# First attention of a cross-attention and experts kernel: score tiles regrouped as four, three and two, and the transpose of the maxima placed after two output jobs

## The chip, the cores and the metric

The kernel runs on one core of one Trainium2 chip. The metric is the device time of one execution in microseconds, lower is better.

## What is computed

The reference is two layers of cross-attention and feed-forward over x of shape (2, 1024, 256). The change touches only the first attention. There the 1024 rows of the layer-normed x of each of two batches are the queries, and the keys and values are the 77 rows of the context (some of them masked) and the same 1024 rows:

```python
x = x + _L0_xattn_ref(ctx_1024, _layernorm(x), mask, g1, b1, g2, b2, Wq, Wkv, Wout)
# in it: 16 heads of 64
q = ln_lat @ Wq                                  # ln_lat: the layer-normed x, 1024 rows a batch
kv = jnp.concatenate([xn, ln_lat], axis=1) @ Wkv # 77 context rows and the 1024 rows
weight = softmax(where(full_mask, q k^T * scale^2, -max))
out = einsum('bhln,bhnd->bhld', weight, v) ; return out @ Wout
```

So each head has 1024 queries a batch and 1024 + 77 keys. After it come a mixture of eight experts, a second attention with 16 heads of 16, and a quantised feed-forward.

## The kernel before

`attention_phase` is written by hand for each engine. It loops over 8 pairs of heads (`PAIRS`), and in each pair over 4 units (`UNITS`): a unit is 512 queries (`TB`) of one batch, so units 0 and 1 are batch 0 and units 2 and 3 are batch 1. That makes 32 units. In one unit TensorE works through the jobs of `unit_order(j)`, in the order of that list:

- `("s", t)`, nine of them (`NKT`): a tile of scores, 128 keys by 512 queries for both heads (the ninth has the 77 context keys). Eight matmuls (line 842): three products of high and low parts and one that adds the row of negated maxima `qm`. They go to one of two score buffers `sc`. ScalarE then takes the exponential (line 655, 657 for the ninth tile) into one of six buffers `probs`, and GpSimd adds the tile to the running sum `acc` (lines 602, 607).
- `("v", t)`, nine: the probabilities of tile t times the values, into `po` (line 850).
- Side jobs for the neighbouring units, which share three PSUM banks `side`, given out in turn (job number modulo 3): sixteen `max` jobs (line 801, one 128 by 512 product of queries by keys for the next unit; VectorE reduces it to a maximum, line 711), two `cmax` jobs over the context keys (line 806, reduced at line 714; after the second a further reduce gives `negmax`, line 719), one `turn` (line 811, a transpose of `negmax`; VectorE copies it to `maxrow`, line 725, and two DMAs of SyncE put it into `qm`, line 553), `q` and, in units 0 and 2, three `k` jobs (line 797, projections of queries and keys for a later unit; ScalarE takes the high part at line 631, VectorE the low part at line 747), one `sum` (line 819) and one `inv` (line 824) for the denominators of the unit before, and four `out` jobs (line 830, the output projection of the unit before; VectorE scales and adds into x, line 737).

The rule for a bank is in `bank_free`: before side job n TensorE waits until VectorE has finished the last job that used the same bank, which is job n-3. The kinds `max`, `cmax` and `out` come in pairs (`PAIRED`), and the first of a pair waits for the banks of both, so job n of a pair also waits for job n-2:

```python
bank_free(n)
if kind in PAIRED and i % 2 == 0:
    bank_free(n + 1)
```

The other waits that matter here: `turn` waits for `negmax_done`; `sum` waits until GpSimd has added all tiles of the unit before; score tile g waits for the exponential of tile g-2; and a unit begins with `pe.wait_ge(row_in, ...)`, the landing of its row of maxima. ScalarE, VectorE and SyncE run the same list of jobs in the same order, each the kinds that are its own. So the list in `unit_order` is what sets the order of the work on four engines.

Of the kernel before, what the change touches and what calls it, by code (L numbers as in the profile page):

```python
# [430 lines left out]
UNITS = 4  # L431
# [12 lines left out]
def unit_order(j):  # L444
    m = [("max", i) for i in range(16)]
    s, v = [("s", t) for t in range(NKT)], [("v", t) for t in range(NKT)]
    k = [[("k", i)] if j % 2 == 0 else [] for i in range(3)]
    out = [("out", i) for i in range(4)]
    first = [s[0], *m[0:2], s[1], *m[2:4], s[2], *m[4:6], *k[0], s[3], *m[6:8], s[4], *m[8:10], ("sum", 0), *v[0:4]]
    second = [("inv", 0), s[5], *m[10:12], s[6], *m[12:14], *k[1], s[7], *m[14:16], *v[4:7]]  # L450
    third = [("cmax", 0), ("cmax", 1), s[8], ("turn", 0), *out[0:2], *k[2], ("q", (j + 2) % UNITS), *out[2:4], *v[7:9]]
    return first + second + third


def attention_phase(nc, wraw, wrest, par_in, wout, mask, mask_cols, yh, yl, ctx_h, ctx_l, v_dram, x, ident):
    orders = [unit_order(j) for j in range(UNITS)]
    plan = [[job for job in order if job[0] in SIDE] for order in orders]
    flat = [job for unit in plan for job in unit]
# [1892 lines left out]
```

## Time and profile before

| | |
|---|---|
| runs | 1549.66, 1553.0 and 1561.32 us, median 1553.0 us |
| the profiled execution | 1564.55 us, its span in the trace 1562.8 us |
| PE busy in the span | 1339.6 us (86%) |
| DVE busy | 974.6 us (62%) |
| ACT busy | 676.9 us (43%) |
| POOL busy | 710.0 us (45%) |
| the 32 units of the first attention | from about 109 to about 1023 us |

PE is TensorE's matmuls, PEld its weight loads, DVE VectorE, ACT ScalarE, POOL GpSimd, SP SyncE. A row of the timeline has a start, a time from the start of the first to the end of the last instruction of a merged run, the engine, the line, the operation with what it writes and reads, the count, and in brackets the idle time in front of it with what ended it. Matmuls are pipelined, so the time between two starts says more than the time of one.

### The profile page before, as it was taken

How to read it: one execution, taken by the hardware profiler on the slowest of the kernel's cores; microseconds unless marked ns; L12 is line 12 of the kernel's file. 1: busy time of each engine (PE TensorE's matmuls, PEld its weight loads, DVE VectorE, ACT ScalarE, POOL GpSimd, SP SyncE). 2: the span in 40 equal slices, each digit the busy share in tenths (PEclk: the TensorE clock that was granted, in tenths of full speed). 3: DMA queues.
4: the chain of work that ended last, by engine and by line, in shares of the span. 5: the costliest groups of instructions: out<-in, count | busy, mean ns of one | idle time of the engine just before them, and what ended most of it. 6: DMA issues, size and time to landing. Idle time of an engine off the chain costs nothing. (4 is left out here: it accounts for less than half of the span.)

```text
span 1562.8 us, 24542 instructions
## 1 busy us (share of the span) xinstructions
PE 1339.6 (86%) x8338; PEld 830.5 (53%) x8349; DVE 974.6 (62%) x1751; ACT 676.9 (43%) x897; POOL 710.0 (45%) x323
## 2 busy tenths in 40 slices
PE   6969999999999999999999999979996767579208
PEld 4745555555555555555555555547665555468108
DVE  5265565556656656555656556563886598565984
ACT  5224343444443444343444344335554433347753
POOL 3416667577576675666675676632001322100000
PEclk9979999999999999999999999989997788889659
DMA  5420000000000000000000000032002000000001
GB/s 200 177 58 1 16 15 0 15 15 0 15 15 0 15 15 15 0 16 6 11 15 15 0 15 0 0 107 75 1 1 94 1 1 1 1 1 0 0 1 55
DMA packets 38122, 38.49 MB, mean 25 GB/s; under 512 B 2606, under 2 KB 34714, under 8 KB 38068
## 3 DMA queue, kind: packets, MB, share of 16 engines
q1 hardware_dynamic: 38068, 37.75, 7.3%
q8 instruction: 36, 0.59, 0.2%
q14 instruction: 18, 0.15, 0.0%
HBM read 26.49 MB, written 11.12 MB: 24 GB/s over the span
## 5 line engine op out<-in xcount | busy, mean ns | idle before, releaser
L607 POOL TENSOR_TENSOR att_acc<-att_acc,att_probs 128x1024 f32<-128x1024 f32 (+1 forms) x224 | 531.2, 2371 | 86.9 <-ACT att_probs L655 46.7
L711 DVE TENSOR_REDUCE att_mx<-att_side 128x1 f32<-128x512 f32 x528 | 339.0, 686 | 88.2 <-PE att_side L801 87.1
L655 ACT ACTIVATE att_probs<-att_sc 128x1024 f32<-128x1024 f32 x256 | 261.8, 1025 | 227.9 <-PE att_sc L842 219.6
L850 PE MATMUL att_po<-att_probs,att_v 128*64 128x512 f32 (+1 forms) x1152 | 268.5, 601 | 0.0
L602 POOL TENSOR_TENSOR att_acc<-att_probs 128x1024 f32<-128x1024 f32 x32 | 76.6, 2394 | 245.1 <-ACT att_probs L655 245.1
L850 PEld LDWEIGHTS att_po<-att_probs,att_v 128*64 128x64 f32 (+1 forms) x1152 | 74.2, 136 | 143.1 <-issue 133.2
L737 DVE SCALAR_TENSOR_TENSOR res_x<-att_side,att_o_inv,res_x 128x256 f32<-128x256 f32 x264 | 115.6, 479 | 35.6 <-PE att_side L830 25.3
L842 PE MATMUL att_sc<-att_qh,att_kh 64*128 64x512 f32 (+1 forms) x576 | 126.5, 434 | 7.0 <-ACT att_probs L655 2.8
L801 PE MATMUL att_side<-att_kh,att_qh 64*128 64x512 f32 x528 | 123.6, 463 | 6.6 <-DVE att_mx L711 5.4
L842 PE MATMUL att_sc<-att_qm,att_onesr 64*128 64x512 f32 (+1 forms) x576 | 115.1, 392 | 0.6 <-issue 0.6
L842 PE MATMUL att_sc<-att_qh,att_kl 64*128 64x512 f32 (+1 forms) x576 | 115.5, 396 | 0.0
L842 PE MATMUL att_sc<-att_ql,att_kh 64*128 64x512 f32 (+1 forms) x576 | 114.4, 392 | 0.0
L2256 PE MATMUL ffn_pm<-ffn_wt_h,res_yh 128*128 128x256 f32 x96 | 28.1, 292 | 66.1 <-DVE res_yl L2203 66.1
L657 ACT ACTIVATE att_probs<-att_sc,att_mcol 77x1024 f32<-77x1024 f32 x32 | 35.5, 1109 | 113.0 <-PE att_sc L842 113.0
L830 PE MATMUL att_side<-att_wop,att_o_raw 64*128 64x256 f32 x528 | 80.0, 398 | 5.2 <-DVE res_x L737 3.8
L842 PEld LDWEIGHTS att_sc<-att_qh,att_kh 64*128 64x128 f32 (+1 forms) x576 | 53.6, 181 | 55.2 <-issue 47.1
L801 PEld LDWEIGHTS att_side<-att_kh,att_qh 64*128 64x128 f32 x528 | 50.2, 186 | 59.7 <-DVE att_mx L711 52.2
L1549 POOL TENSOR_TENSOR nar_pr<-nar_pr,nar_tot 128x1232 f32<-128x1232 f32 x16 | 35.9, 2247 | 88.4 <-DVE nar_tot L1710 88.4
L797 PE MATMUL att_side<-res_yh,att_wh 128*128 128x512 f32 x136 | 62.7, 461 | 14.5 <-ACT att_wl L622 9.8
L1983 POOL PARTITION_ALL_REDUCE ffn_scale<-ffn_peak x5 | 2.1, 426 | 155.4 <-DVE ffn_peak L2120 123.3
L1147 ACT ACTIVATE moe_hidden<-moe_pup 128x512 bf16<-128x512 f32 (+1 forms) x96 | 50.0, 594 | 47.0 <-PE moe_pup L1384 47.0
L731 DVE RECIPROCAL att_o_inv<-att_side 128x8 f32<-128x8 f32 x33 | 6.9, 208 | 101.4 <-PE att_side L824 101.4
(314 smaller groups left out, 2444.8 us busy)
## 6 DMA issues: line engine op xcount, KB each, us to landing
v_scratch<-val_vs SPq DMA_DIRECT2D x16, 512.0 KB
att_v<-v_scratch SPq DMA_DIRECT2D x16, 512.0 KB
moe_raw<-w_upT SPq DMA_DIRECT2D x2, 1408.0 KB
res_x<-x SPq DMA_DIRECT2D x4, 512.0 KB, 6.7
moe_raw<-w_downT SPq DMA_DIRECT2D x2, 1024.0 KB, 6.4
out<-res_x SPq DMA_DIRECT2D x4, 512.0 KB, 2.9
att_qm<-att_maxrow SPq DMA_DIRECT2D x66, 2.0 KB
wv_raw<-L_xattn_Wkv SPq DMA_DIRECT2D x1, 1024.0 KB
```

The source lines that it names most:

```text
L602: nc.gpsimd.tensor_tensor(a[:, :, :], probs[(j * NKT) % PSLOTS][:, :, :], slot[:, :, :], ALU.add).then_inc(acc_done, 2)
L607: nc.gpsimd.tensor_tensor(a[0:rows, :, :], a[0:rows, :, :], slot[0:rows, :, :], ALU.add).then_inc(acc_done, 1)
L655: nc.scalar.activation(dst, src, ACT.Exp).then_inc(exp_done, 1)
L711: nc.vector.tensor_reduce(mx[:, 4 * head + tile, half:half + 1], bank[:, :], AX.X, ALU.max).then_inc(side_done, 1)
L737: last = nc.vector.scalar_tensor_tensor(out=x[:, tile + at, :], in0=bank[:, at * D:(at + 1) * D], scalar=o_inv[:, 4 * head + local + at:4 ...
L797: last = pe.matmul(bank[:, 0:w], wt[:, k, s, :], rhs, start=(m == 0), stop=(m == 5))
L801: last = pe.matmul(bank[:, :], qh[unit % 2][rows, tile * P:(tile + 1) * P], kh[kslot][rows, half * TB:(half + 1) * TB], start=True, stop=True)
L830: last = pe.matmul(bank[:, tile * D:(tile + 1) * D], o_raw[rows, local * P:(local + 1) * P], wop[rows, :], start=(tile == 0), stop=True, s ...
L842: last = pe.matmul(dst[0:rows, h, :], kk[rows_of[h], cols], qq[rows_of[h], :], start=(m == 0), stop=(m == 3))
L850: last = pe.matmul(po[rows_of[h], :], v[j // 2][0:rows, t, rows_of[h]], pr[0:rows, h, :], start=(t == 0), stop=(t == NKT - 1), skip_group_ ...
L1147: nc.scalar.activation(hidden[n % 2][0:HR[i], i, :], pup[i][0:HR[i], :], ACT.Relu).then_inc(relu_done, 1)
L1549: nc.gpsimd.tensor_tensor(p, p, tot[n % 2][:, :].unsqueeze(2).to_broadcast([P, H1, C]), ALU.mult).then_inc(norm_done, 1)
```

## The change

Only the list changes; it is one line longer, so every line of the kernel behind it has a number higher by one in the changed kernel.

```diff
-    first = [s[0], *m[0:2], s[1], *m[2:4], s[2], *m[4:6], *k[0], s[3], *m[6:8], s[4], *m[8:10], ("sum", 0), *v[0:4]]
-    second = [("inv", 0), s[5], *m[10:12], s[6], *m[12:14], *k[1], s[7], *m[14:16], *v[4:7]]
-    third = [("cmax", 0), ("cmax", 1), s[8], ("turn", 0), *out[0:2], *k[2], ("q", (j + 2) % UNITS), *out[2:4], *v[7:9]]
+    first = [s[0], *m[0:2], s[1], *m[2:4], s[2], *m[4:6], *k[0], s[3], *m[6:8], ("sum", 0), *v[0:3]]
+    second = [("inv", 0), s[4], *m[8:10], s[5], *m[10:12], *k[1], s[6], *m[12:14], *v[3:6]]
+    third = [s[7], *m[14:16], ("cmax", 0), ("cmax", 1), s[8], *out[0:2], *k[2], ("turn", 0), ("q", (j + 2) % UNITS),
+             *out[2:4], *v[6:9]]
```

The same jobs are done. Score tiles, maxima and values fall into parts of 5/10/4, 3/6/3 and 1/0/2 before, and of 4/8/3, 3/6/3 and 2/2/3 now. The first place is TensorE around the last maxima of unit 0. Before, in the order of its queue (sc, probs and side carry their buffer numbers):

```order
L801 MATMUL att_side0<-att_kh0,att_qh1 128x512
L801 MATMUL att_side1<-att_kh0,att_qh1 128x512
L850 MATMUL att_po<-att_probs4,att_v0 64x512 x2
L850 MATMUL att_po<-att_probs5,att_v0 64x512 x2
L919 REGISTER_ALU
L850 MATMUL att_po<-att_probs0,att_v0 64x512 x2
L882 REGISTER_ALU x2
L806 MATMUL att_side2<-att_kh0,att_qh1 128x78 x4
L806 MATMUL att_side0<-att_kh0,att_qh1 128x78 x4
```

The same place now:

```order
L851 MATMUL att_po<-att_probs5,att_v0 64x512 x2
L843 MATMUL att_sc1<-att_qh0,att_kh0 128x512 x2
L843 MATMUL att_sc1<-att_ql0,att_kh0 128x512 x2
L843 MATMUL att_sc1<-att_qh0,att_kl0 128x512 x2
L843 MATMUL att_sc1<-att_qm0,att_onesr 128x512 x2
L883 REGISTER_ALU x2
L802 MATMUL att_side0<-att_kh0,att_qh1 128x512
L802 MATMUL att_side1<-att_kh0,att_qh1 128x512
L883 REGISTER_ALU x2
L807 MATMUL att_side2<-att_kh0,att_qh1 128x78 x4
L807 MATMUL att_side0<-att_kh0,att_qh1 128x78 x4
```

The three tiles of values between the last two maxima and the context maxima have gone ahead of the score tile, and the second context job takes bank side0 directly behind the maximum that filled it. The second place is TensorE around the transpose in unit 1, which has no `k` job. Before:

```order
L811 MATMUL att_side1<-res_ident,att_negmax 8x128
L882 REGISTER_ALU x2
L911 REGISTER_ALU
L830 MATMUL att_side2<-att_wop,att_o_raw 128x256 x2
L830 MATMUL att_side0<-att_wop,att_o_raw 128x256 x2
L882 REGISTER_ALU
L797 MATMUL att_side1<-res_yh,att_wh 128x512
L797 MATMUL att_side1<-res_yl,att_wh 128x512
```

Now:

```order
L831 MATMUL att_side1<-att_wop,att_o_raw 128x256 x2
L831 MATMUL att_side2<-att_wop,att_o_raw 128x256 x2
L883 REGISTER_ALU
L811 REGISTER_ALU
L812 MATMUL att_side0<-res_ident,att_negmax 8x128
L883 REGISTER_ALU
L798 MATMUL att_side1<-res_yh,att_wh 128x512
L798 MATMUL att_side1<-res_yl,att_wh 128x512
```

The projection of the queries used the bank of the transpose before; now it uses the bank of the first of the two outputs, side1.

## Rows read from the trace of the kernel before

**Rows 1.** Busy time by engine of the 32 units, then granted clock, DMA share, GB/s
```profile
109.00:1023.00 914.00, 882.51 (x5562) 479.33 (x5564) 545.46 (x1036) 378.19 (x447) 607.79 (x256) 1.00 0.03 9
```

**Rows 2.** Groups by line, 109 to 1023 us: busy, mean ns, idle before and its releasers
```profile
L607 POOL TENSOR_TENSOR att_acc<-att_acc,att_probs 128x1024 f32<-128x1024 f32 (+1 forms) x224 | 531.2, 2371 | 86.9 <-ACT att_probs L655 46.7 <-ACT att_probs L657 27.0
L711 DVE TENSOR_REDUCE att_mx<-att_side 128x1 f32<-128x512 f32 x512 | 328.7, 686 | 86.1 <-PE att_side L801 85.0
L655 ACT ACTIVATE att_probs<-att_sc 128x1024 f32<-128x1024 f32 x256 | 261.8, 1025 | 227.9 <-PE att_sc L842 219.6
```

**Rows 3.** Waits of PE, 110 to 1030 us: total us, times, longest
```profile
PE att_side L811 <- DVE att_negmax L719: 6.5, 32, 0.2
PE att_side L819 <- DVE att_mx L711: 5.4, 31, 0.2
PE att_side L830 <- DVE res_x L737: 3.8, 16, 0.2
```

**Rows 4.** Timeline of PE in an even unit, 449 to 482 us
```profile
469.18 0.40 PE L801 MATMUL att_side<-att_kh,att_qh 64*128 64x512 f32 x2
469.51 2.80 PE L850 MATMUL att_po<-att_probs,att_v 128*64 128x512 f32 x12
472.24 0.65 PE L806 MATMUL att_side<-att_kh,att_qh 64*128 64x78 f32 x8
...
474.05 0.27 PE L811 MATMUL att_side<-res_ident,att_negmax 128*8 128x128 f32 x1 [0.21 <-DVE att_negmax L719]
474.34 1.22 PE L830 MATMUL att_side<-att_wop,att_o_raw 64*128 64x256 f32 x8
475.49 0.30 PE L797 MATMUL att_side<-ctx_h,att_wh 128*128 128x78 f32 x1
...
476.40 0.50 PE L797 MATMUL att_side<-res_yh,att_wh 128*128 128x512 f32 x1
...
477.98 1.14 PE L830 MATMUL att_side<-att_wop,att_o_raw 64*128 64x256 f32 x8
...
480.92 0.50 PE L842 MATMUL att_sc<-att_qh,att_kh 64*128 64x512 f32 x2
```

**Rows 5.** Timeline of DVE in the same unit
```profile
469.62 1.29 DVE L711 TENSOR_REDUCE att_mx<-att_side 128x1 f32<-128x512 f32 x2
472.91 0.87 DVE L714 TENSOR_REDUCE att_mx<-att_side 128x4 f32<-128x312 f32 x2 [2.01 <-PE att_side L806]
...
474.48 0.28 DVE L725 CAST att_maxrow<-att_side 8x128 fp32r<-8x128 f32 x1 [0.48 <-PE att_side L811]
475.48 1.85 DVE L737 SCALAR_TENSOR_TENSOR res_x<-att_side,att_o_inv,res_x 128x256 f32<-128x256 f32 x4 [0.72 <-PE att_side L830]
```

**Rows 6.** Timeline of PE ahead of the units, 89 to 105 us
```profile
90.47 0.49 PE L801 MATMUL att_side<-att_kh,att_qh 64*128 64x512 f32 x2 [1.12 <-DVE att_kl L747]
...
91.72 0.50 PE L801 MATMUL att_side<-att_kh,att_qh 64*128 64x512 f32 x2 [0.76 <-DVE att_mx L711]
...
102.16 1.08 PE L806 MATMUL att_side<-att_kh,att_qh 64*128 64x78 f32 x8 [0.78 <-DVE att_mx L711]
```

**Rows 7.** Timeline of PE in the odd unit behind it, 480 to 508 us
```profile
498.83 0.65 PE L806 MATMUL att_side<-att_kh,att_qh 64*128 64x78 f32 x8
...
501.02 1.23 PE L830 MATMUL att_side<-att_wop,att_o_raw 64*128 64x256 f32 x8
502.18 0.50 PE L797 MATMUL att_side<-res_yh,att_wh 128*128 128x512 f32 x1
...
504.07 1.21 PE L830 MATMUL att_side<-att_wop,att_o_raw 64*128 64x256 f32 x8 [0.24 <-DVE res_x L737]
```

**Rows 8.** DMA traffic, 474 to 481 us in 40 slices
```profile
GB/s 0 0 0 0 0 0 0 0 0 0 0 9 3 0 0 12 0 0 0 0 0 0 0 0 0 0 0 0 0 0 0 0 0 0 0 0 0 0 0 0
```

**Rows 9.** The one fall of the clock within the units, as in rows 1
```profile
681.20:688.20 7.00, 6.36 (x28) 4.20 (x25) 3.30 (x6) 3.07 (x3) 2.09 (x1) 0.52 0.05 13
```

**Rows 10.** Timeline of PE just ahead of that fall
```profile
680.36 0.51 PE L842 MATMUL att_sc<-att_qh,att_kh 64*128 64x512 f32 x2 [2.43 <-issue]
```

## The prediction

> **What bounds the kernel now.** I read the busy times of the stretch with the 32 units first. TensorE is busy for 882.51 of 914.00 us at full granted clock, VectorE for 545, GpSimd for 608, ScalarE for 378 [rows 1]. Busy matmuls alone do not prove the bound, so I read next who waits for whom by line: the reduces of VectorE and the exponentials of ScalarE were idle ahead of them almost only for TensorE (85.0 of 86.1 us, 219.6 of 227.9 us), and GpSimd for the exponentials [rows 2]. TensorE itself waits little: 6.5 us in 32 times for the negated maxima at the transpose, 5.4 us in 31 times at the `sum` job, 3.8 us in 16 times at an output job [rows 3]. So in these units the time is TensorE's queue, taken in order. No work is added or dropped, and what the change does to the time is what it does to the gaps in that queue: 914 us over 32 units are 28.6 us a unit, and 1 us of gap in each is 32 us.
>
> **The change part by part.**
>
> *Regrouping of scores, maxima and values.* All the same matmuls run. A score tile that leaves the first part joins a later one with its two maxima beside it, so the rhythm of one tile and two maxima stays, and so does the number of places where TensorE goes from maxima to another kind. I take 0 for the regrouping itself. What hides the rest: ScalarE needs 1.025 us a tile and GpSimd 8 adds of 2.37 us, 19 us of a unit of 28.6 us [rows 2], and their tiles now come more evenly. If that cover failed, the `sum` job would wait for GpSimd; the adds of the unit before have the whole first part for it. The wait of `sum` for VectorE [rows 3] stays: it still comes directly behind a pair of maxima and needs the bank of the job three before. Bounds for it: all 5.4 us gone, or twice as much.
>
> *Context maxima directly behind the last maxima.* This is the main term. `cmax` is a pair; the bank of its second job is that of the first of the last two `max` jobs. Before, three tiles of values (469.51 to 472.24, 2.73 us) stood between, VectorE's two reduces ran from 469.62 to 470.91, and `cmax` did not wait [rows 4, 5]. Now nothing stands between. What this costs can be read ahead of the units, where pairs of maxima follow each other bare: starts at 90.47 and 91.72, so 1.25 us from pair to pair with 0.76 us of idle for the reduce, and the context pair there waited 0.78 us for the same reduce [rows 6]. The sum agrees from the other side: the reduce starts 0.44 us behind its matmuls (469.18, 469.62) and takes 0.69 us, 1.13 us, and the rest is the way back to TensorE. Without a wait the next kind starts 0.33 us behind the pair (469.18 to 469.51) [rows 4]. So 1.25 - 0.33 = 0.92 us a unit; the idle that the rows print is smaller, 0.78, as it counts from the modelled end of a matmul. I take 0.87 us, nearer to the distance of the starts, as starts are what adds up. Bounds: 0.76 and 0.92 us. Queued behind it on TensorE are score tile 8, the outputs and all the rest of the unit; nothing of it can pass.
>
> *The transpose two outputs later.* Out of its old place goes its wait, 0.21 us, and its own 0.29 us (474.05 to 474.34). From `cmax` to the first output it was 474.34 - 472.24 = 2.10 us, and becomes 2.10 - 0.50 = 1.60 us [rows 4]. The reduces of the context maxima and of `negmax` are behind it in time, since in the old order they let the transpose go 1.81 us behind `cmax` and now 2.75 us or more are there; the transpose no longer waits.
>
> But the banks shift by one. Before, `q` used the bank of the transpose, which a short copy had freed; now, in odd units, it uses that of the first output, and in even ones, where `k` stands between, that of the second. VectorE starts on the outputs 1.14 us behind TensorE's start of them (474.34, 475.48) and needs 1.85 us for both, 0.93 us each [rows 4, 5]. With 0.06 us back to TensorE (my reading of the odd unit: the two outputs there end at 501.02 + 1.14 + 1.85 = 504.01, and the waiting job starts at 504.07 [rows 7]):
>
> - even units: `q` starts 1.14 + 1.85 + 0.06 = 3.05 us behind the first output. Without that wait it would be 1.15 (outputs) + 0.91 (`k`) + 0.29 (transpose) = 2.35 us. From `q` to the next outputs is 477.98 - 476.40 = 1.58 us. From `cmax` to these: 1.60 + 3.05 + 1.58 = 6.23 us, against 477.98 - 472.24 = 5.74 us before: +0.49 us.
> - odd units: `q` starts 1.14 + 0.93 + 0.06 = 2.13 us behind the first output, against 1.16 + 0.3 without the wait. From `cmax` to the next outputs 1.60 + 2.13 + 1.58 = 5.31 us, against 504.07 - 498.83 = 5.24 us before, where the second outputs waited for the first (0.24 us, the 16 times of rows 3) [rows 7]: +0.07 us. That old wait goes, as it has been waited out at `q`.
>
> Bounds: if `q` did not wait, 0.70 us less in even and 0.67 us less in odd units; above, the half microsecond of the old transpose not given back.
>
> *The row of maxima.* The copy to `maxrow` now stands behind two outputs on VectorE, so SyncE's two DMAs go out later. In an odd unit the copy ends about 1.14 + 1.85 + 0.28 = 3.27 us behind the first output, and the unit ends 2.13 + 1.58 us, plus 2.94 us (477.98 to 480.92), plus one more tile of values (2.73 / 3 = 0.91 us), that is 7.56 us behind it: 4.3 us are left. In the old order the copy ended at 474.76 and the packets ended in the 16th slice of 0.175 us, by 476.8 [rows 4, 5, 8]: 2.1 us, so over 2 us remain for the semaphore. I take 0; it costs the difference if landing and semaphore need more than 4.3 us.
>
> *Sum.* A pair of units: 2 x 0.87 + 0.49 + 0.07 = 2.30 us, and 16 pairs 36.8 us. On the profiled execution of 1564.55 us that is 1601.3 us, 2.4% more. That execution lies 0.7% above the median of the runs, 1553.0 us; on the median I get 1553 + 37 = 1590 us.
>
> **The rivals.**
>
> *A. Only the removed waits count.* If VectorE's reduce were early enough at `cmax` and `q`, the waits of rows 3 would go: 6.5 + 3.8 + 5.4 = 15.7 us less, 1537 us, the other side. For it: VectorE has nothing to do when the last two maxima arrive. Against: the bare pair in rows 6 shows the wait with an idle VectorE. Chance 0.05.
>
> *B. The new waits take the place of others.* If later gaps of a unit shrank by what `cmax` waits (the score tile behind it, the waits at `sum` and `k`), about a third would be left, some 10 us, 1563 us. For it: three parts of even size put less strain on VectorE at a unit's start. Against: the waits that it could absorb are small [rows 3]. Chance 0.08.
>
> *C. The clock falls.* Within the units the granted clock fell once, to 0.52 for 7.00 us [rows 9], that is from the level of 2.4 GHz to that of 1.2 GHz, behind an idle of 2.43 us of TensorE [rows 10]; for the rest it is 1.00 [rows 1], with some three waits of 0.2 us in each unit. A fall costs half of 7 us, 3.5 us. One fall in each of the 32 units would make 112 us and 1702 us, one in each of the 8 loops over units 28 us and 1618 us. Against it: no single wait that I expect comes near 2.43 us, and the 0.2 us waits did nothing. Chance 0.05. The Trainium skill, TensorE: Matmul & The Clock Gate, section A second HAM failure mode: psum-queue depth-cycling, speaks for this rival: matmul groups that cycle through PSUM banks with short idles between can make the clock swing between its levels. By that rule the new idles at each turn of the banks would bring the falls of this rival; the existing ones, of the same kind and shorter, did not.
>
> *D. The row of maxima comes late.* If landing and semaphore took 5.3 us in place of less than 4.3 us, all units would start 1 us later, 32 us more, 1622 us. The packets' 2.1 us [rows 8] speak against it. Chance 0.04.
>
> **How the numbers follow.** The forecast has 0.78. Faster or slower by over 1% is 15.5 us, about what a measurement of this kernel can tell from no change. Faster over 1%: A, 0.05. Within 1%: B, 0.08. Slower: the forecast, C and D, 0.87. The forecast's own bounds: with 0.76 us at `cmax`, the wait at `sum` gone and `q` waiting half as long, 37 - 3.5 - 5.4 - 11 = 17 us, 1570 us; upwards 0.92 us at `cmax` and the wait at `sum` doubled, 37 + 1.6 + 5.4 = 44 us, and some us for how the runs scatter, 1604 us. The range 1570 to 1604 leaves out A to D and little of the forecast.
>
> **What would show it.** Right: in the waits of TensorE 32 waits of `cmax` for the reduce of line 712, near 0.8 us each, some 25 us; 32 waits of `q` for line 738, 0.3 to 0.7 us each; none of the transpose, none of the second outputs; in the stretch of the units TensorE busy for the same time in some 951 us instead of 914 us, clock 1.00. Wrong: `cmax` without a wait; a wait of score tile 0 for a DMA; several stretches of granted clock 0.5 within the units; or the `sum` job waiting for GpSimd.

## The result: 3.1% slower

Four executions of the changed kernel took 1600.19 to 1611.02 us, median 1603.85 us, against a median of 1557.16 us before. The ratio is 1.031 (95% interval 1.027 to 1.035), which is 48 us. I had forecast 1590 us, a ratio of 1.024, and 37 us. The direction and the larger of the two waits were right; one term was too large and one was missing, and the missing one was as large as half of what I had summed.

Ratios here leave out executions that lie more than 1.5% above the fastest of the same kernel, which matters in e9 and e13 alone, where such times are named.

### The profile page after: what moved, and what is told of

Its sections match the earlier page's. It is cut to its first block and busy times, and to the rows that moved or that the text cites. A ratio compares the mean times of both kernels' runs of the same rounds, so it can differ in the third digit from the quotient of the medians.

```text
span 1599.6 us, 24542 instructions
## 1 busy us (share of the span) xinstructions
PE 1333.9 (83%) x8338; PEld 828.0 (52%) x8349; DVE 972.8 (61%) x1751; ACT 677.2 (42%) x897; POOL 709.2 (44%) x323
## 5 line engine op out<-in xcount | busy, mean ns | idle before, releaser
L843 PE MATMUL att_sc<-att_qm,att_onesr 64*128 64x512 f32 (+1 forms) x576 | 117.4, 395 | 4.3 <-issue 4.2
L798 PE MATMUL att_side<-res_yh,att_wh 128*128 128x512 f32 x136 | 62.7, 461 | 34.6 <-DVE res_x L738 20.5
L831 PE MATMUL att_side<-att_wop,att_o_raw 64*128 64x256 f32 x528 | 76.3, 395 | 0.1
L677 ACT ACTIVATE att_o_raw<-att_po 128x512 f32<-128x512 f32 x32 | 19.2, 600 | 105.3 <-PE att_po L851 105.3
L831 PEld LDWEIGHTS att_side<-att_wop,att_o_raw 64*128 64x128 f32 x528 | 53.5, 186 | 18.3 <-issue 13.6
```

The lines of the kernel that those rows point to most:

```text
L798: last = pe.matmul(bank[:, 0:w], wt[:, k, s, :], rhs, start=(m == 0), stop=(m == 5))
L831: last = pe.matmul(bank[:, tile * D:(tile + 1) * D], o_raw[rows, local * P:(local + 1) * P], wop[rows, :], start=(tile == 0), stop=True, s ...
L843: last = pe.matmul(dst[0:rows, h, :], kk[rows_of[h], cols], qq[rows_of[h], :], start=(m == 0), stop=(m == 3))
```

## The profile after

The profiled execution took 1601.4 us, span 1599.6 us, so 36.8 us more than the span of before. That this equals my sum is a coincidence. From the first score matmul of the loop to the `sum` job behind it the kernel before took 915.71 us (109.22 to 1024.93) and the changed one 957.63 us (108.77 to 1066.40), 41.9 us more; outside the loop this execution was 5.1 us shorter, and the code there is the same. These are the waits of TensorE from 110 to 1075 us of the changed kernel (total us, times, longest):

```profile
PE att_side L807 <- DVE att_mx L712: 24.9, 32, 0.8
PE att_side L798 <- DVE res_x L738: 20.5, 32, 0.7
PE att_sc L843 <- issue: 13.9, 8, 2.2
PE att_side L798 <- ACT att_wl L623: 5.7, 8, 0.7
PE att_side L820 <- DVE att_mx L712: 2.8, 16, 0.2
```

Against [rows 3]: the context maxima wait 32 times for the reduce, the projection of queries 32 times for the outputs; the waits of the transpose and of the second outputs are gone; the `sum` job waits half as often. That was forecast, but for two things. The wait of the `sum` job was to stay whole. And in the third row a score tile waits for nothing that the profile shows, 13.9 us in all. Before there was 3.1 us of it in two places, one of them [rows 10].

The even unit again, TensorE in time (the rows that answer to [rows 4]):

```profile
543.44 0.39 PE L802 MATMUL att_side<-att_kh,att_qh 64*128 64x512 f32 x2
544.61 0.65 PE L807 MATMUL att_side<-att_kh,att_qh 64*128 64x78 f32 x8 [0.78 <-DVE att_mx L712]
...
546.04 1.13 PE L831 MATMUL att_side<-att_wop,att_o_raw 64*128 64x256 f32 x8
547.11 0.30 PE L798 MATMUL att_side<-ctx_h,att_wh 128*128 128x78 f32 x1
...
548.11 0.27 PE L812 MATMUL att_side<-res_ident,att_negmax 128*8 128x128 f32 x1
549.01 0.50 PE L798 MATMUL att_side<-res_yh,att_wh 128*128 128x512 f32 x1 [0.64 <-DVE res_x L738]
...
550.60 1.14 PE L831 MATMUL att_side<-att_wop,att_o_raw 64*128 64x256 f32 x8
...
572.36 0.65 PE L807 MATMUL att_side<-att_kh,att_qh 64*128 64x78 f32 x8 [0.78 <-DVE att_mx L712]
...
577.40 1.14 PE L831 MATMUL att_side<-att_wop,att_o_raw 64*128 64x256 f32 x8
```

The last two rows are of the odd unit behind it: its context maxima and its second outputs.

VectorE beside the even unit (answers to [rows 5]):

```profile
543.86 1.29 DVE L712 TENSOR_REDUCE att_mx<-att_side 128x1 f32<-128x512 f32 x2 [2.78 <-PE att_side L802]
545.28 0.87 DVE L715 TENSOR_REDUCE att_mx<-att_side 128x4 f32<-128x312 f32 x2
...
547.10 1.86 DVE L738 SCALAR_TENSOR_TENSOR res_x<-att_side,att_o_inv,res_x 128x256 f32<-128x256 f32 x4 [0.73 <-PE att_side L831]
548.88 0.23 DVE L748 TENSOR_TENSOR att_kl<-att_side,att_kh 128x78 fp32r<-128x78 f32 x1
549.02 0.27 DVE L726 CAST att_maxrow<-att_side 8x128 fp32r<-8x128 f32 x1
```

From the last maxima to the context maxima it is 1.17 us (544.61 - 543.44), 0.84 us more than the 0.33 us without a wait. From the context maxima to the first output it is 1.43 us, where I had 1.60: without the transpose behind the score tile its start-up goes too. The query projection starts at 549.01, 0.05 us behind the end of the two outputs on VectorE (547.10 + 1.86 = 548.96), 2.97 us behind the first output, where I had 3.05. From the context maxima to the second outputs it is 5.99 us in the even unit (550.60 - 544.61), where it was 5.74 and I had 6.23, and 5.04 us in the odd one (577.40 - 572.36), where it was 5.24 and I had 5.31.

The loop over pairs of heads shows the rest. These are the first matmuls of four passes of the changed kernel, the values near the end of a pass, and a matmul 4 us into the last of the four:

```profile
225.72 0.50 PE L843 MATMUL att_sc<-att_qh,att_kh 64*128 64x512 f32 x2
...
343.09 0.51 PE L843 MATMUL att_sc<-att_qh,att_kh 64*128 64x512 f32 x2
...
457.77 2.80 PE L851 MATMUL att_po<-att_probs,att_v 128*64 128x512 f32 x12
462.30 0.50 PE L843 MATMUL att_sc<-att_qh,att_kh 64*128 64x512 f32 x2 [1.73 <-issue]
...
583.18 0.50 PE L843 MATMUL att_sc<-att_qh,att_kh 64*128 64x512 f32 x2 [1.91 <-issue]
...
587.14 0.38 PE L843 MATMUL att_sc<-att_qm,att_onesr 64*128 64x512 f32 x1 [1.62 <-issue]
```

and of one pass of the kernel before:

```profile
450.20 0.50 PE L842 MATMUL att_sc<-att_qh,att_kh 64*128 64x512 f32 x2
...
564.01 0.50 PE L842 MATMUL att_sc<-att_qh,att_kh 64*128 64x512 f32 x2
```

A pass of four units takes 113.81 us before and 117.37 us now (225.72 to 343.09): 3.56 us more, 28.5 us in 8 passes, where I had 4.60 and 36.8. I call this the steady part. The next takes 119.21 us (343.09 to 462.30), the one after it 120.88 us (462.30 to 583.18), and those that follow 120.4 to 121.3 us. Between them TensorE is idle for 1.7 to 2.2 us at the jump back to the loop's start, and in three of the five passes behind such a jump again some 4 us later, by 0.9 to 1.6 us (587.14). At the same place code comes in. The profile page's table of DMA queues has for the kernel before

```profile
q8 instruction: 36, 0.59, 0.2%
```

and for the changed kernel

```profile
q8 instruction: 72, 1.18, 0.3%
```

that is 16 KB a packet. By their times in the trace, a pass has either none of them or nine: two some 4.4 us before the pass begins, the third some 1.5 us into it, the others along it. The changed kernel had nine in each of its last five passes, the kernel before two and seven around its one slow start at 680.36 us. I call such a pass a pass with fetches. An execution without any has 27 packets in all, as the experiments show.

## The experiments

Each has five rounds beside the kernel before on the same chip. The diffs are in `unit_order`, against the changed kernel if nothing else is said. Lengths of passes are differences between the starts of their first score matmuls, read as above, and the time of the loop goes to the `sum` job behind it, as above.

**e1, the changed kernel unedited.**

> The changed kernel once more, nothing edited. Theory: the 32 units take in steady state 58.7 us a pair of units (1.86 us more than before, 30 us in all); on top of that, passes of the loop over pairs of heads in which TensorE's code is fetched anew cost about 3.3 us each (2 us idle at the loop's start and some us at half clock), and how many passes do so differs from execution to execution. So the same waits (context maxima 24.9 us, projections of queries 20.5 us), runs that scatter by up to 20 us, and a number of instruction packets that is not 72 again but anything from 36 to about 90. Rival: the fetches belong to this order of the code; then 72 packets and five idle times of about 2 us at the loop's start again, and a scatter no larger than before's.

Ratio 1.031 (1.028 to 1.034), 1600.72 to 1611.0 us. The page of the profile has 81 packets:

```profile
q8 instruction: 81, 1.33, 0.4%
```

and the idle times at the loop's start are 18.0 us in 12. Two of its eight passes have no fetches, six have them. The loop takes 964.8 us; in e12, which has the same order and no fetches, it takes 938.9 us. So the fetches cost 26 us, 4.3 us a pass. Of that 3.0 us (18.0 / 6) is idle, in two places at the loop's start. The rest goes with the granted clock, which fell to half, from the level of 2.4 GHz to that of 1.2 GHz, for 3.4 or 6.8 us behind four of the six; it was not measured by itself. So neither side is quite right: the number of packets is not tied to 72, but fetches in nearly all passes do belong to this kernel.

**e2, the kernel before unedited.**

> The kernel before once more, nothing edited. Theory (fetches differ by execution): ratio 1.00 within its interval, waits as in the first profile, the number of instruction packets not tied to 36. Rival (fetches belong to the order of the code): 36 packets and one idle time of 2 to 3 us at the loop's start again.

Ratio 0.999 (0.996 to 1.001), 27 packets, no idle at the loop's start. The 36 packets of the first profile were that execution's own: the kernel before has the fetches now and then.

**e3, values back between the two kinds of maxima.**

```diff
-    second = [..., *m[12:14], *v[3:6]]
-    third = [s[7], *m[14:16], ("cmax", 0), ("cmax", 1), s[8], ...
+    second = [..., *m[12:14]]
+    third = [s[7], *m[14:16], *v[3:6], ("cmax", 0), ("cmax", 1), s[8], ...
```

> The changed kernel with the three tiles of values put back between the last two maxima and the context maxima (score tile 7, maxima, values 3 to 5, context maxima, score tile 8); all else as changed. Theory: the wait of the context maxima for the reduce (24.9 us) goes and nothing takes its place, a unit is 0.87 us shorter, 28 us in all: ratio to before about 1.01 (the transpose's part about 0, the fetches as they fall). Wait of the projections for the outputs' VectorE work stays near 20 us. Rival (the regrouping into 4, 3 and 2 costs by itself): the wait goes, but the time comes down by less than 15 us.

Ratio 0.995 (0.993 to 0.997), 27 packets, a pass 113.7 us. Waits of TensorE, 110 to 1075 us:

```profile
PE att_side L798 <- DVE res_x L738: 20.5, 32, 0.7
```

stays, that of the context maxima is gone. The steady part falls by 3.6 us a pass (117.37 to 113.75), 29 us, 0.91 us for each of 32 waits, near the upper bound that I had. The grouping as 4, 3 and 2 costs nothing: with the values between, a pass is as long as before. With fetches gone too, the whole loss is gone. The loop takes 910.5 us, as in e2 (910.5 us), so where the 0.5% lies by which this version is ahead of before stays open.

**e4, the transpose back in its old place.**

```diff
-             s[8], *out[0:2], *k[2], ("turn", 0), ("q", ...
+             s[8], ("turn", 0), *out[0:2], *k[2], ("q", ...
```

> The changed kernel with the transpose of the maxima back in its old place, directly behind score tile 8; the context maxima stay directly behind the last maxima. Theory: the later transpose costs 0.0 us a pair of units (0.21 us more in even units, 0.21 less in odd ones), so the time is that of the changed kernel, ratio to before 1.02 to 1.03; the wait of the projections for the outputs goes (20.5 us), and the waits of the transpose for the negated maxima and of the second outputs come back, with the start-up of the transpose behind them. My prediction's own sum would have it 9 us faster than the changed kernel (0.49 + 0.07 us a pair). The wait of the context maxima stays at 25 us.

Ratio 1.016 (1.013 to 1.018), 27 packets. Waits of TensorE, 110 to 1075 us:

```profile
PE att_side L807 <- DVE att_mx L712: 24.9, 32, 0.8
...
PE att_side L812 <- DVE att_negmax L720: 6.6, 32, 0.2
```

A pass takes 117.4 us, as with the late transpose. So the steady cost of the late transpose is nothing: its 20.5 us of waits for the outputs are paid for elsewhere. The waits that it removes are 6.6 us here and 3.6 us of the second outputs; that the rest is the start-up of the transpose in its old place is my account and was not measured by itself. The equal length was expected. But the median fell by 25 us against e1, whose fetches cost 26 us, and this I had expected of no such edit. What had moved with the transpose was not the steady part but whether code is fetched.

**e5, the transpose alone, in the kernel before.** The same edit the other way round, in the old groups.

> The kernel before with the transpose alone moved behind two outputs (and k). Theory: even units cost about 0.2 us more, odd ones 0.25 us less, 0.0 us a pair of units: ratio 1.00, and a pair stays at 57.0 us. Waits: the projections of queries for the outputs 20 us in 32 times, the negated maxima and the second outputs none. My prediction's sum for this part alone: 0.56 us a pair, 9 us, ratio 1.006. Fetches of code in the loop, if they go with the wait of the last projection of a pass: one or more passes with 9 instruction packets; if they need the context maxima's wait as well: none.

Ratio 1.000 (0.998 to 1.001), a pass 113.8 us, 27 packets; the query projections wait 20.4 us in 32 times. The sum of my prediction for this part, 9 us, is refuted, and the late transpose alone brings no fetches.

**e6 and e7, the transpose back in unit 3 alone, and in all but unit 3.** Unit 3 is the one that ends a pass.

```diff
+    turn = [("turn", 0), *out[0:2], *k[2]] if j == 3 else [*out[0:2], *k[2], ("turn", 0)]   # e6; e7: j != 3
-             s[8], *out[0:2], *k[2], ("turn", 0), ("q", ...
+             s[8], *turn, ("q", ...
```

> The changed kernel with the transpose in its old place in unit 3 alone, the unit that ends a pass of the loop. Theory L (the fetches go with what TensorE's queue looks like at the end of a pass): no idle at the loop's start, 27 instruction packets as in the run with the transpose back everywhere, and the time falls by nearly the whole 25 us of that run: ratio 1.015 to 1.018. Rival T (the fetches go with the length of a pass or with anything else in units 0 to 2): 5 or 6 idle times of 2 us at the loop's start, 72 or more packets, ratio 1.03.

> The mirror of the run before: the changed kernel with the transpose late in unit 3 alone, and in its old place in units 0 to 2. Theory L: the fetches are back, 5 or 6 passes with 9 packets and about 4 us each, ratio near 1.03. Rival T: none, ratio 1.015. In both the steady pair of units is 58.75 us.

e6: ratio 1.018 (1.016 to 1.020), 27 packets, no idle. e7: ratio 1.031 (1.029 to 1.033), 81 packets, in the waits of TensorE

```profile
PE att_sc L843 <- issue: 21.2, 12, 2.2
```

One place in the list, at the end of the pass, has the whole effect; three units with the same wait elsewhere have none. Theory L holds in this pair and T falls. The edits from e1 to e11 put the same jobs in another order, and every one of these profiles has the same 8349 weight loads of TensorE, so they do not move the ends of the loop in the code. They do change the order and the waits of unit 3 together; no run here has the one without the other.

**e9, the changed order in unit 3 alone; units 0 to 2 as before.**

```diff
     first, second, third = ...            # as before
+    if j == 3:
+        first, second, third = ...        # as changed
```

> The kernel before in units 0 to 2 and the changed order in unit 3 alone. Theory (the fetches need both new waits in the last unit of a pass and nothing else): 5 or 6 passes of the loop with 9 instruction packets, 20 to 25 us, and the context maxima's wait in 8 units, 0.9 us each, 7 us: ratio 1.015 to 1.02. Rival (they need the longer units 0 to 2 as well): at most one or two passes with fetches, ratio 1.005.

Six of eight executions took 1554.7 to 1566.9 us and two 1590.5 and 1596.2 us. The one profiled is the longest, with 90 packets and seven passes with fetches, the idle at the loop's start 22.7 us in 13; the ratio without the two long ones is 1.005 (1.003 to 1.008), 8 us, near the 7 us of the context maxima. So both waits in unit 3 are enough for the fetches, but then they come, by the times, in some executions only. With the same waits in all units they came in both profiles (the first and e1) and, by the times, in every execution. The ratio is the one that the rival had, the two long executions are what the theory had, and neither said that both would occur.

**e10, the values between in unit 3 alone.**

```diff
-    second = [..., *m[12:14], *v[3:6]]
-    third = [s[7], *m[14:16], ("cmax", 0), ("cmax", 1), s[8], ...
+    second = [..., *m[12:14]]
+    top = [s[7], *m[14:16], *v[3:6]] if j == 3 else [*v[3:6], s[7], *m[14:16]]
+    third = [*top, ("cmax", 0), ("cmax", 1), s[8], ...
```

> The changed kernel with the three tiles of values between the last maxima and the context maxima in unit 3 alone; the transpose stays late everywhere. Theory (both waits in unit 3 are needed): the context maxima's wait goes in 8 units (0.9 us each, 7 us) and the fetches go nearly all, so the time falls by 7 us plus about 20 us: ratio near 1.013, at most two passes with fetches. Rival (the projection's wait in unit 3 is enough as long as passes are long): 5 or 6 passes with fetches stay, ratio 1.026.

Ratio 1.014 (1.013 to 1.016), 27 packets, as the theory had it; the context maxima still wait 18.7 us in 24 times and the projections 20.5 us in 32. Without the wait of the context maxima in unit 3 the late transpose there had no fetches in this profile, nor in those of e3 and e5; in e8, below, it had them in two passes. So the wait makes them frequent, and is not needed for every one of them.

**e12, the loop's code moved by half a packet.**

```diff
+            for _ in range(64):
+                pe.transpose(side[0][0:8, 0:P], negmax[:, :], ident[:, :])
             with pe.Fori(0, PAIRS) as p:
```

> The changed kernel with 64 small transposes (128 instructions of TensorE, of no use to the result, some 5 us once) ahead of the loop over pairs of heads, so that the loop's code lies elsewhere by half of an instruction packet of 16 KB, and nothing in the loop differs. Theory (the fetches go with the times in unit 3, not with where the code lies): 5 or 6 passes with 9 packets again, 20 to 25 us, ratio 1.031 to 1.034. Rival (where the loop's ends lie in the packets decides): no fetches, 27 packets, ratio near 1.019.

Ratio 1.017 (1.014 to 1.020), and that with 7.15 us of transposes in it:

```profile
107.46 7.15 PE L870 MATMUL att_side<-res_ident,att_negmax 128*8 128x128 f32 x64 [1.48 <-DVE att_ql L748]
```

The waits within the loop are the same to 0.1 us:

```profile
PE att_side L807 <- DVE att_mx L712: 24.9, 32, 0.8
PE att_side L798 <- DVE res_x L738: 20.5, 32, 0.7
```

and there are 27 packets, no idle at the loop's start, 117.4 us a pass. My theory, that only the times in unit 3 matter, fell; the rival had it. This run was on a chip of its own, on which the changed kernel unshifted was not run; the fetches were seen on three other chips (e1, e7, e13).

**e13 and e14, the same with 128 and with 8 transposes.**

> The changed kernel with 128 small transposes ahead of the loop, 256 instructions, so a whole packet of 16 KB if an instruction is 64 bytes (twice the shift of the run before, some 14 us once). Theory P (what counts is where the loop's code lies within the packets): the fetches are back as in the changed kernel, 5 or 6 passes with 9 packets, about 25 us, so ratio to before 1.031 + 14/1556 = 1.040. Rival A (a delay or any padding ahead of the loop removes them): 27 or 28 packets, ratio 1.018 + 0.009 = 1.027.

> The same with 8 small transposes, 16 instructions, a sixteenth of a packet (under 1 us once). Theory P with a border that lies near the loop's start or end: gone or fewer fetches already here. Theory P with a border far away, or a need for a large shift: 5 or 6 passes with fetches as in the changed kernel, ratio 1.031. Rival A: gone, ratio 1.018.

e13: ratio 1.047 (1.043 to 1.051), with 14.14 us of transposes in it, one execution of 3306.58 us left out:

```profile
q8 instruction: 91, 1.49, 0.4%
```

seven passes with fetches. e14: ratio 1.033 (1.030 to 1.036), 81 packets, six passes with fetches. Their loops take 967.5 and 974.4 us, 28.6 and 35.6 us more than that of e12, 4.1 and 5.9 us a pass with fetches. So it is neither the padding nor the delay that helps: 256 instructions of shift bring the fetches back, 16 do not remove them, 128 do. The three shifts agree with theory P; where the border lies they do not tell.

**e8 and e11, meant to beat both.** Both have the values between as in e3, the transpose early in even units and late in odd ones (e8) or late in unit 1 alone (e11), the `sum` job behind the first tile of values.

```diff
-    first = [..., *m[6:8], ("sum", 0), *v[0:3]]
+    first = [..., *m[6:8], *v[0:1], ("sum", 0), *v[1:3]]
```

> A version meant to beat both: groups of 4, 3 and 2 with the three tiles of values between the last maxima and the context maxima, the transpose late in odd units and early in even ones, and the sum job behind the first tile of values instead of directly behind a pair of maxima. Theory: 56.9 us a pair as with the values between, less 0.2 us for the even transpose, less 0.1 to 0.3 us for the wait at the sum job: 56.5 us, 8 us in all against before, ratio 0.990 to 0.995, without fetches. Rival: the sum job's own place costs as much as its wait; then 56.7 us and ratio 0.995.

> The version meant to beat both once more, with the transpose early in unit 3 too, so late in unit 1 alone. Its own order gives back 0.25 us in 8 units, 2 us. Theory: its fetches (two passes, 9 us in the profile of the run before it) came from the late transpose in unit 3 and go, so the executions scatter less and the median falls by some us: ratio 0.992 to 0.995. Rival: fetches in a pass or two come with any order, as in the first profile of the kernel before; then the ratio is 0.997 to 1.00.

e8: ratio 0.996 (0.994 to 0.998), 1542.7 to 1560.85 us, 45 packets in its profile and two of its passes with fetches. e11: ratio 0.998 (0.996 to 0.999), 27 packets, six of seven executions within 1545.9 to 1549.1 us. A pass without fetches takes 112.9 to 113.2 us in both, 0.6 to 0.9 us less than before, 5 to 7 us in all: the wait of the `sum` job for VectorE is gone. Both are ahead of before by less than 1%, as e3 is, and less than I expected (0.990 to 0.995 for e8, 0.992 to 0.995 for e11). e8 had fetches, which I had expected to be absent; e11 had none in its profile and still came out at the ratio of the rival, which stays open.

## Why the prediction was right and wrong

- **What bounds the units: right.** All steady differences are gaps in TensorE's queue; ScalarE, VectorE and GpSimd only waited longer for it.
- **Regrouping at 0: right.** In e3 a pass has the length of before. The `sum` job's wait, which I had left whole, halved, 2.6 us less, within the bounds.
- **Context maxima: right in place and size.** 0.87 us forecast; 0.84 us from the starts, 0.91 us a wait from the length of the passes with and without it (e3). The bare pair ahead of the units [rows 6] was the right row to read.
- **The transpose and the projection: mechanism right, term mis-sized.** I had +0.49 us in even and +0.07 us in odd units, 9 us in all; e4 and e5 show passes of equal length with and without it, to 0.1 us. The waits came as said, but I had counted the transpose out of its old place with its own 0.29 us and its wait only. The path from context maxima to first output fell to 1.43 us, not 1.60, and VectorE began on the outputs 1.06 us behind them (547.10 - 546.04), not 1.14. Measured from the context maxima to the second outputs, the even unit lost 0.25 us (5.99 - 5.74) and the odd one gained 0.20 us (5.24 - 5.04), 0.05 us a pair in place of my 0.56.
- **The row of maxima: right.** No unit waits for it.
- **The step that failed: the list of terms itself.** My sum took the gaps between the jobs of a unit for all that the change can do. The starts of the passes were not in it. In this kernel a pass with fetches costs some 4 us. The changed kernel has five and six of them in its two profiles, 19 and 26 us (957.6 and 964.8 us of loop against 938.9 us in e12), and the kernel before one, 5 us (915.7 against 910.5 us in e2), or none. Steady 28.5 us and some 20 us of fetches make the 48 us measured; my 37 us were 8 us too many in the one and 20 us too few in the other.
- **Rival C, the falling clock, saw a symptom.** The clock fell to half for 3.4 to 6.8 us in some passes of the changed kernel, but behind the idle at the loop's start, and e4 has neither. The 0.8 us waits left it at 1.00 in e4 and e12, where no stretch of the loop falls; by the rule that I cited for this rival (the Trainium skill, TensorE: Matmul & The Clock Gate, A second HAM failure mode: psum-queue depth-cycling) they might have swung it, and the traces do not agree.
- **What I could have seen.** [rows 10] is the first matmul of a pass, idle for 2.43 us by "issue", and the profile's row of instruction packets was on record beside it (36 packets). I used the row for the clock alone.

What a fetch is, the runs show only from outside: an idle at the jump back, packets of 16 KB, a dependence on the last unit's waits and on where the loop's code lies. The Trainium skill, Runtime: NRT & Kernel Launch, section Instruction fetch mechanics, gives TensorE room for 2048 instructions, refilled in blocks of 256, and a fetch by DMA when a taken branch leads out of the current window of two blocks. One pass has 5562 / 8 = 695 matmuls and as many weight loads [rows 1], with waits and registers an estimated 1600 instructions. By a window of two blocks every jump back over them would fetch; the profiles with 27 packets do not agree with that. With the 2048 instructions of the Trainium skill they fit, but closely: by my estimate they lie in seven or eight of the eight blocks, depending on where the loop begins. The shifts by 128 and 256 instructions agree with blocks of 256. The nine packets of a pass with fetches would be nine such blocks, more than the loop lies in. That TensorE's sequencer, when it is held up in unit 3, reads on behind the loop and pushes out the loop's first block is my reading; this count agrees with it, but no run here shows it. Also open is why the two waits together bring fetches in nearly every pass where one brings few or none, why e9 does it in some executions only, and why e14 pays more for each pass.

## What to carry to other kernels

When a producer and the job that reuses its bank come to stand next to each other, read the cost where the same pair already runs bare in the profile, and count distances between starts, not the idle that is printed. Before a large loop's order is changed, look at the first instruction of each pass: an idle "by issue" there, with instruction packets beside it, is a cost of its own that small shifts in time or place switch on and off. Compare a change in such a kernel by the steady pass as well as by the total; here moving the code by 128 instructions took 19 to 26 us off the loop, where the waits that the edit added cost 28.5 us.

## What the runs showed of the hardware that was not expected

- A TensorE loop of 695 matmuls and as many weight loads a pass ran with no code traffic behind its first pass (27 packets in all, eight of the profiles) or with nine packets of 16 KB in a pass, with 1.6 to 2.4 us of idle at the jump back and about 4 us a pass in all (5.9 us in e14), half-clock stretches included.
- Once begun it went on to the last pass in both profiles of the changed kernel; in e14 one pass in between had none, and in the kernel before and in e8 it lasted one pass at a time.
- The same loop, moved by 128 instructions, had no fetches; by 16 or 256, six and seven passes with them.
- The granted clock fell to half at the start of most passes with fetches, behind idles of 1.6 us and more (three of five in the changed kernel's profile, four of six in e1), and never for 32 idles of 0.8 us, one in 29 us (e4, e12).
